# Sum of squares and broadcast of the inverse norm in fp32r instead of float32

## The edit

The tiles `o2f` and `rrow` are declared fp32r, and the two matmuls that read them use the fp32r constants as they are. The writers of both tiles (VectorE and ScalarE) stay as they were, but for the type that they write.

```diff
-        o2f = sb("o2f", [128, 8 * 128], F32)
+        o2f = sb("o2f", [128, 8 * 128], F32R)
         rmsT = sb("rmsT", [128, 8 * 128], BF16)
-        rrow = sb("rrow", [1, 256], F32)
+        rrow = sb("rrow", [1, 256], F32R)
...
                     for cht in range(8):
                         i = t.matmul(out=pd[0][0:1, 0:128],
-                                     lhsT=ones_col[:].bitcast(F32),
+                                     lhsT=ones_col[:],
                                      rhs=o2f[:, cht * 128:(cht + 1) * 128],
                                      start=(cht == 0), stop=(cht == 7))
...
                     i = t.matmul(out=pd[0][:, 128:256],
-                                 lhsT=ones_row[:].bitcast(F32),
+                                 lhsT=ones_row[:],
                                  rhs=rrow[0:1, 0:128], start=True, stop=True)
```

## The program it belongs to

```python
xn = _layernorm(x, axis=-1)
x = x + attn(xn, Wq, Wk, Wv, Wf, g_w, Wo) + ffn(xn, w_gate, w_up, w_down)
...
# the end of attn: o is [B, T, 1024], from a gated two-pass recurrence
o = jax.nn.silu(o)
o32 = o.astype(jnp.float32)
rms = o32 * jax.lax.rsqrt(jnp.mean(o32 * o32, axis=-1, keepdims=True) + EPS)
return (rms * g_w).astype(hidden_states.dtype) @ Wo.T
```

## The kernel as it stood

| what | before |
|---|---|
| time, median of 2 runs | 5698.67 us (5687.34 to 5710.01) |
| the profiled execution, its time | 5681.54 us |
| its span | 5679.6 us (cores: 5662.9 to 5679.6 us) |
| TensorE busy | 2292.5 us (40%) |
| VectorE busy | 2157.0 us (38%) |
| ScalarE busy | 1436.3 us (25%) |
| L1436, sum of squares, matmuls | 256 records, 56.2 us busy |
| L1467, broadcast, matmuls | 32 records, 11.0 us busy |
| L1488, output projection, matmuls | 256 records, 87.5 us busy |
| L1261, VectorE cast of 1x512 into fp32r | 0.678 us each |
| the last two blocks, start to start (o2f at L1411) | 5623.15 and 5650.51 us |

### Its profile

One profiled execution on the slowest core, in us unless ns is written; L12 is line 12 of the kernel. 1 busy time (PEld: TensorE's weight loads), 2 busy tenths in 40 slices (PEclk: granted clock), 3 DMA queues, 4 the chain that ended last, 5 costly groups with the idle time before them and its releaser, 6 DMA issues.

```text
span 5679.6 us, 37329 instructions; the slowest of 8 cores (5662.9 to 5679.6 us)
## 1 busy us (share of the span) xinstructions
PE 2292.5 (40%) x10678; PEld 1037.7 (18%) x10678; DVE 2157.0 (38%) x4980; ACT 1436.3 (25%) x2000; POOL 292.4 (5%) x487
## 2 busy tenths in 40 slices
PE   0000444444444244444444345524643355525453
PEld 0000222222222122222222112101210121112111
DVE  4544444444444444444444333132232233132312
ACT  0000444444444244444444322001200021002100
POOL 0001000000000000000000000100011000100010
PEclk9999766666666566666666567556765676557656
DMA  7766100000000300000000122322222121312131
GB/s 237 287 222 193 42 17 23 17 23 17 23 17 10 83 17 23 17 23 17 23 17 19 39 78 63 89 70 62 82 63 83 51 86 58 96 44 78 61 97 46
DMA packets 201143, 371.53 MB, mean 65 GB/s; under 512 B 127216, under 2 KB 135408, under 8 KB 193776
## 3 DMA queue, kind: packets, MB, share of 16 engines
q0 software_dynamic: 67056, 230.72, 13.2%
q1 hardware_dynamic: 133888, 138.43, 8.6%
HBM read 314.58 MB, written 41.94 MB: 63 GB/s over the span
## 4 chain that ended last, share of the span: by engine, by line
PE 27%; DVE 24%; DMA 24%; ACT 15%; issue 9%; DVEq 1%; SPq 0%; ACTq 0%; POOLq 0%; POOL 0%
DMA wdslab<-wdq_s 6%; PE pd L1335 4%; PE pd L1141 4%; PE pd L1147 3%; PE ps_f L490 3%; DMA wslab<-wgq_s 3%; DMA wslab<-wuq_s 3%; ACT L740 3%; DVE tmpu L634 2%; DVE s1b L651 2%; DVE s1f L648 2%; PE pd L1488 2%; DVE tmpu L639 2%; ACT L563 1%; ACT L519 1%
## 5 line engine op out<-in xcount | busy, mean ns | idle before, releaser
L1335 PE MATMUL pd<-wdslab,gcvt 128*128 128x512 bf16 x1024 | 443.0, 585 | 362.2 <-DMA wdslab<-wdq_s 236.0
L490 PE MATMUL ps_f<-wf_b,xnT 128*128 128x512 bf16 x512 | 227.0, 622 | 743.0 <-DVE s2b L661 514.6
L1141 PE MATMUL pd<-xqTg,wslab 128*128 128x512 bf16 x1024 | 294.4, 439 | 417.0 <-DMA wslab<-wuq_s 340.3
L441 ACT ACT_TABLE_LOAD x64 | 82.1, 1283 | 1142.9 <-DVE lncol L434 1142.9
L1159 ACT ACT_TABLE_LOAD x128 | 164.2, 1283 | 650.9 <-PE pd L1147 650.9
L827 ACT ACT_TABLE_LOAD x128 | 164.2, 1283 | 625.2 <-DVE eok L819 625.2
L1177 DVE TENSOR_TENSOR guT<-pd,sgT 128x512 f32<-128x512 f32 x128 | 88.5, 692 | 586.6 <-ACT sgT L1159 586.6
L1323 DVE CAST gcvt<-guqT 128x256 bf16<-128x256 int8 x256 | 74.5, 294 | 585.5 <-PE pd L1335 585.5
L1147 PE MATMUL pd<-xqTg,wslab 128*128 128x512 bf16 x1024 | 267.1, 408 | 0.0
L762 PE MATMUL ps_m<-identb,qtb 128*128 128x128 bf16 x256 | 47.5, 288 | 535.6 <-DVE qtb L750 535.6
L1335 PEld LDWEIGHTS pd<-wdslab,gcvt 128*128 128x128 bf16 x1024 | 108.9, 123 | 695.5 <-issue 687.5
(11 more groups left out here) (188 smaller groups left out, 5013.7 us busy)
## 6 DMA issues: line engine op xcount, KB each, us to landing
wdslab<-wdq_s POOLq DMA_DIRECT2D x256, 256.0 KB, 2.9
wtmp<-wgT SPq DMA_DIRECT2D x16, 2048.0 KB, 10.9
wtmp<-wuT SPq DMA_DIRECT2D x16, 2048.0 KB, 10.6
wtmp<-wdT SPq DMA_DIRECT2D x64, 512.0 KB, 4.2
xin<-x POOLq DMA_DIRECT2D x64, 512.0 KB, 4.9
wslab<-wgq_s POOLq DMA_DIRECT2D x32, 1024.0 KB, 6.0
wslab<-wuq_s POOLq DMA_DIRECT2D x32, 1024.0 KB, 6.0
wgq_s<-wqb POOLq DMA_DIRECT2D x8, 1024.0 KB, 14.7
```

The costliest lines, as they stand in the source:

```text
L490: i = t.matmul(out=dst_ps[:], lhsT=xnTs(dc), rhs=wsb[:, dc * 512:(dc + 1) * 512], start=(dc == 0), stop=(dc == 7))
L1141: i = t.matmul(out=pdg[:, 0:512], lhsT=wslab[:, gbase + dc * 512 + isl * 128: gbase + dc * 512 + (isl + 1) * 128], rhs=xqTg[:, dc * GTOK:( ...
L1335: i = t.matmul(out=pd[sg * 2 + bi2][:, half * 512:(half + 1) * 512], lhsT=gcvt[:, ppd * 256 + bi2 * 128: ppd * 256 + (bi2 + 1) * 128], rhs ...
```

## On the chip

The kernel needs nearly the same time, 0.48% less.

| what | before | after |
|---|---|---|
| time, median | 5687.34 us (5679.7 to 5710.01, 13 runs) | 5659.41 us (5653.91 to 5681.83, 14 runs) |
| ratio | | 0.9952, 95% interval 0.9939 to 0.9965 |
| the profiled execution, its time | 5681.54 us | 5681.83 us |
| sum of squares, L1436 | 256 records, 56.2 us busy | 128 records, 16.2 us busy |
| broadcast, L1467 | 32 records | 16 records |

The change took 0.48% off, 27 us (0.0048 x 5687), with an interval of 20 to 35 us. The profiled execution of the changed kernel is one of its longest: cores 4 and 5 ran the gate and up products (L1141, L1147) at a granted clock of 0.72 to 0.75 where the others had 0.78 or more, and took 208 to 214 us from the first to the last of a group instead of 202 to 206. So its span says nothing of the gain, and stages are compared one by one.

What follows compares the result with a forecast made beforehand. It took each closing-loop block as a serial chain across engines. Savings of 1.6 us (sum) and 0.34 us (broadcast) made 1.9 us a block, 31 us over 16, less a small clock give-back: 5670 us, range 5645 to 5698 us.

Steps and rivals of the forecast that it cites:

- The main cause: Closing loop, 16 blocks: each block a serial chain of about 27.4 us, so TensorE time saved there comes off the end.
- the main term: Sum of squares in the closing loop: eight matmuls fall from 3.57 to about 2.0 us a block, 1.6 us less.
- the yardstick: Scan's four 128-column fp32r matmuls, 0.12 us apart at 2.4 GHz, taken as 0.24 us at 1.2 GHz for the sum.
- The broadcast: Broadcast of the inverse norm in the closing loop: from 0.76 to about 0.42 us a block, 0.34 us less.
- The give-back by the clock: Output projection: clock may rise later; expected small, at most 1.8 us a block or 29 us in all.
- VectorE's writes: Writing the rounded type in the closing loop should cost what it did; a 1x512 cast took 0.68 us.
- the slower kernel that was thought possible: Low clock in projections (29 us) plus doubled VectorE writes (40 us): about 5737 us; chance of over 2% slower 0.02.

## Looking back

### Why the prediction of 5670 us was right

**The main cause was named rightly.** The kernel got 27 us faster (ratio 0.9952, interval 0.9939 to 0.9965) because the eight matmuls of the sum of squares, in fp32r (the rounded float32 type) instead of float32, run in 1.01 us instead of 3.54 (mean), and lie on a serial chain that is walked 16 times. With the sum alone in fp32r the ratio was 0.9949, with the broadcast alone 0.9994. Issuing the float32 sum twice lengthened the 16 blocks by 41.6 us and the time by 44 us: what is added or taken there reaches the end. Over the 16 blocks the sum fell from 56.6 to 16.2 us on the mean core.

**The size of the main term was wrong.** The prediction had the sum fall to 2.0 us a block, 1.6 us less; it fell by 2.5. The step that failed is the yardstick: four fp32r matmuls of 128 columns in the scan stood 0.12 us apart at 2.4 GHz, so 0.24 at 1.2 GHz. But those load 128 stationary columns each, and the sum loads one. With a 128x128 stationary matrix in its place the eight took 1.94 us, the predicted figure; with the column of ones 1.01. At 1.2 GHz the step comes to 128 cycles with one stationary column and to some 256 with 128 of them, as if the load of 128 columns stood between the matmuls. The Trainium skill ("TensorE: Matmul & The Clock Gate", LDWEIGHTS (loading the stationary operand)) says that a weight load costs by its columns, P / 1.2 ns, which is 107 ns for 128. The step grew by 0.12 us at 1.2 GHz, which is near it; at 2.4 GHz, in the scan, a whole step with 128 stationary columns took 0.12 us, and at one cycle for each of 128 streamed columns (0.05 us, an estimate) that leaves 0.07 us for the load, less than the figure. In float32 the same matmul took two records of 0.21 us, four cycles a column. The Trainium skill ("FP8 and Floating Point Precision", TensorE Precision Notes) says that true float32 takes four passes through the array; the trace agrees in time, though it shows two records.

**The broadcast was nearly right.** 0.34 us a block was expected, 5.4 us in all; it fell from 0.76 to 0.44 us in the last block and by 4.1 us in all, since in some blocks it had taken less than 0.76 us before.

**The give-back by the clock was seen, and is small.** The output projections, which start at 1.2 GHz and end at 2.4, came to 91.8 us against 87.3 on the mean core: 4.5 us lost, of the 29 us that were given as the bound. With the sum alone in fp32r they took 91.3, with the broadcast alone 85.1, so it is behind the shorter sum that the clock rises later. When the sum was made longer the projections did not gain (87.4 us); the clock rose within the sum instead.

**VectorE's writes cost nothing more.** The two passes that write the tile took 1.224 to 1.227 us in either type, so the slower kernel that was thought possible, with these writes taking twice as long, did not come about.

**One term was missing.** The blocks got 41 us shorter and the time only 27. Some 10 us went in a stage that the edit does not touch: in both traces of the changed kernel the two passes over the feed-forward down weights, ahead of the scan, took 199 to 200 us against 189, on the mean core, and the 64 loads landed in 4.5 and 4.8 us (median, slowest core) instead of 4.2. It is not fp32r: with the broadcast's matmul issued once more, in the same types, the passes took 189.2 us and the loads 4.1. All three traces of programs of 37041 instructions (two of the changed kernel, one of the variant with 128 stationary columns) show it, and none of the five others. What in that program delays the loads (where the program or the tensors come to lie in memory, for one) was not tried and stays open. With it the sum is 41 - 10 = 31 us, inside the interval of 20 to 35 us. The time of the slowest core does not tell the 10 us apart, since the variant with prompt loads also had a ratio of 0.9951. The mean of the 8 cores over all executions does: with prompt loads and 36 us less in the blocks it fell by 37 us, with late loads and 41 us less by 27 us, and with late loads and 26 us less (the variant with 128 stationary columns) by 15 us.

So the size of the gain was met (28.7 us forecast, 27 us measured), but by luck, through two errors that cancel: a gain taken too small by 15 us in the sum (40.4 against 16 x 1.6), and some 14 us of losses, 4.5 by the clock and 10 in the weight loads, of which the forecast counted some 2 us. The 11 us between 5670 and the measured 5659 us come almost wholly from the start: 5698.67 us was the median of two executions of the kernel before, and of 13 it was 5687.34.

### What to carry to other kernels

A small float32 matmul on a serial chain is worth a look even where TensorE is idle 60% of the time: at 128 columns it takes four cycles a column here, and fp32r one, with a single stationary column. When a duration is borrowed from another line, match the stationary columns as well as the streamed ones, since with 128 of them instead of one the step doubled. And compare the stages that an edit leaves alone: two builds may differ by 10 us in weight loads, and a quarter of the 41 us that the blocks gained was lost in them.

### What the runs showed of the hardware that was not expected

- The landing of the same 512 KB loads differed by program: 4.1 to 4.2 us (median, slowest core) in the traces of five of them, 4.5 to 4.8 in the three traces of the programs of 37041 instructions, for 7 to 10 us over both passes on the mean core.
- Eight more float32 matmuls cost 2.6 us behind the first eight, which take 3.5: the granted clock went from 0.50 to a mean of 0.66 within the run. The projections, which begin 5.3 us after the end of that run, took as long as before (87.4 us over 16 blocks against 87.3).
- In one accumulation of fp32r matmuls of 128 columns the step was 0.22 us with 128 stationary columns and 0.10 us with one, both at 1.2 GHz: as if each load of 128 columns were waited for. In the scan, at 2.4 GHz, it was 0.12 us with 128.
